# Self-attention heads in groups of 8, with even and odd heads on separate halves of the partitions

**Trace summary.** One profiled execution on the slowest core, in us unless ns is written; L12 is line 12 of the kernel. 1 busy time (PEld: TensorE's weight loads), 2 busy tenths in 40 slices (PEclk: granted clock), 3 DMA queues, 4 the chain that ended last, 5 costly groups with the idle time before them and its releaser, 6 DMA issues.

```text
span 1166.8 us, 25029 instructions
## 1 busy us (share of the span) xinstructions
PE 1094.3 (94%) x8258; PEld 935.1 (80%) x8258; DVE 621.8 (53%) x1682; ACT 657.3 (56%) x2470; POOL 327.2 (28%) x233
## 2 busy tenths in 40 slices
PE   4999999998799999889999999899999997976998
PEld 3888888886577777669999999688888886755997
DVE  4666556655565555565631212556566554666443
ACT  3767666765376766444444444466676664643443
POOL 1222222222677667210000000322222223311322
PEclk9999999999899999969999999899999999867999
DMA  5222212225100000000000000000000000100000
GB/s 200 72 55 72 72 54 54 72 72 189 72 1 1 0 0 0 1 1 1 1 1 1 1 1 1 1 2 1 0 0 0 0 1 7 56 1 1 9 9 19
DMA packets 40027, 32.09 MB, mean 28 GB/s; under 512 B 34450, under 2 KB 35748, under 8 KB 39332
## 3 DMA queue, kind: packets, MB, share of 16 engines
q1 hardware_dynamic: 39364, 27.49, 7.4%
q0 software_dynamic: 608, 3.88, 0.9%
HBM read 21.92 MB, written 9.44 MB: 27 GB/s over the span
## 4 chain that ended last, share of the span: by engine, by line
PE 88%; DVE 5%; issue 3%; ACT 2%; POOL 1%; DMA 0%; DVEq 0%; ACTq 0%; SPq 0%; POOLq 0%
PE PJ L359 10%; PE PJ L1355 10%; PE S L373 6%; PE MX L416 5%; PE S L378 5%; PE TP L386 5%; PE OV L403 3%; PE S L80 3%; PE OV L407 3%; PE S L82 3%; PE S L81 3%; PE OV L1590 3%; PE OV L752 3%; PE PJ L752 2%; PE TP L742 2%
## 5 line engine op out<-in xcount | busy, mean ns | idle before, releaser
L469 ACT ACTIVATE arena<-S,small 128x128 f32<-128x128 f32 x512 | 180.9, 366 | 159.9 <-DVE small L560 159.8
L652 POOL TENSOR_TENSOR arena<-arena,small 128x512 f32<-128x512 f32 x128 | 134.0, 1047 | 369.7 <-DVE small L566 369.7
L560 DVE TENSOR_REDUCE small<-S 128x4 f32<-128x512 f32 x128 | 88.1, 689 | 110.0 <-PE S L373 55.3
L359 PE MATMUL PJ<-XTs,wqkv 128*128 128x128 f32 x1024 | 139.2, 286 | 3.2 <-ACT XTv L502 1.3
L359 PEld LDWEIGHTS PJ<-XTs,wqkv 128*128 128x128 f32 x1024 | 129.6, 198 | 12.4 <-issue 1.8
L1355 PEld LDWEIGHTS PJ<-W,arena 128*128 128x128 f32 x1024 | 122.7, 192 | 5.0 <-ACT arena L1422 0.3
L1355 PE MATMUL PJ<-W,arena 128*128 128x128 f32 x1024 | 123.2, 275 | 0.0
L820 ACT ACTIVATE arena<-S,small 128x120 f32<-128x120 f32 x256 | 88.8, 359 | 50.5 <-DVE small L892 50.4
L554 DVE COPY arena<-PJ 64x512 f32<-64x512 f32 x128 | 109.8, 858 | 12.3 <-PE PJ L359 10.3
L469 ACT ACTIVATION_READ_ACCUMULATOR arena<-S,small 128x1 f32 x512 | 104.6, 204 | 0.0
L232 POOL TENSOR_TENSOR rstd<-st,consts 128x12 f32<-128x12 f32 (+1 forms) x12 | 19.7, 1644 | 275.5 <-DVE st L224 275.5
(11 more groups left out here) (279 smaller groups left out, 2351.2 us busy)
## 6 DMA issues: line engine op xcount, KB each, us to landing
v_scratch<-arena SPq DMA_DIRECT2D x16, 512.0 KB, 2.6
arena<-v_scratch SPq DMA_DIRECT2D x16, 512.0 KB, 4.2
W<-in_W SPq DMA_DIRECT2D x2, 2048.0 KB, 10.5
wqkv<-in_wqkv POOLq DMA_DIRECT2D x1, 1536.0 KB, 6.7
W<-in_w13T POOLq DMA_DIRECT2D x1, 1152.0 KB, 5.8
X<-in_x SPq DMA_DIRECT2D x1, 1024.0 KB, 4.9
out<-X SPq DMA_DIRECT2D x4, 256.0 KB, 2.2
ctxT<-in_ctxT SPq DMA_DIRECT2D x1, 960.0 KB, 10.1
```

Of the source, the lines that this page charges most:

```text
L359: ins = pe.matmul(bank[:, c * T:(c + 1) * T], w[:, chunk * 128:(chunk + 1) * 128], t.xT[p], start=True, stop=True)
L469: ins = act.activation(t.P[u][:, j * 128:(j + 1) * 128], m.S[u % 2][:, j * 128:(j + 1) * 128], ACT.Exp, bias=t.negmax[u][:, j:j + 1], accu ...
L560: v.tensor_reduce(t.negmax[u], m.S[u % 2][:, :].rearrange("p (j k) -> p j k", j=HU), AX.X, ALU.max, negate=True).then_inc(s["negmax_ready" ...
L652: po.tensor_tensor(P, P, t.inverse[u].unsqueeze(2).to_broadcast([128, HU, 128]), ALU.mult)\
```

**Starting point.**

| what | value |
|---|---|
| time, median of 3 runs | 1169.16 us (1167.46 to 1169.28) |
| span of the profiled execution | 1166.8 us |
| TensorE matmul busy | 1094.3 us (94%) |
| TensorE weight load busy | 935.1 us (80%) |
| VectorE busy | 621.8 us (53%) |
| ScalarE busy | 657.3 us (56%) |
| GpSimd busy | 327.2 us (28%) |
| TensorE's share of the chain that ended last | 88% |

**Reference program.**

```python
def _L0_attn_ref(x, wq, wk, wv, wo):
    xq = jnp.einsum('bsh,oh->bso', x, wq)          # the same for xk, xv
    # a plain reshape: head h holds tokens 8h to 8h+7, whose 1024 values
    # are cut into 16 rows of 64 each
    xq = xq.reshape(bsz, N_HEADS, seqlen, HEAD_DIM)
    ...
    scores = jnp.einsum('bhid,bhjd->bhij', xq, xk) * SCALE
    scores = jax.nn.softmax(scores, axis=-1)
    out = jnp.einsum('bhij,bhjd->bhid', scores, xv)
    out = out.reshape(bsz, seqlen, N_HEADS * HEAD_DIM)
    return jnp.einsum('bso,ho->bsh', out, wo)

def _L1_attn_ref(inputs, w_qkv, w_o):
    proj = jnp.einsum('bpv,havn->bhapn', inputs, w_qkv)
    q = proj[:, :, 0]; k = proj[:, :, 1]; v = proj[:, :, 2]
    scores = jnp.einsum('bhqn,bhkn->bhqk', q, k) * scale
    attn = jax.nn.softmax(scores, axis=-1)
    out = jnp.einsum('bhqk,bhkn->bhqn', attn, v)
    concat = out.transpose(0, 2, 1, 3).reshape(b, p, h * n)
    return jnp.einsum('bpi,ij->bpj', concat, w_o)
```

**Change tried.** Both attentions now work in two groups of eight heads per batch. Even heads have Q and K on partitions 0 to 63 and odd heads on 64 to 127; the score matmuls alternate between the halves, even heads into one PSUM bank and odd heads into the other. K of attention 1 loses its zeros. In attention 0, to bring heads to their half, the tokens of xT are reordered (even heads first), and a piece of Q or K is made by 16 matmuls of 64 weight columns and 64 moving columns instead of 4 of 128 and 128. A whole bank of values (eight heads) is evacuated at once, the copy of the transposed probabilities goes from ScalarE to VectorE, Q and K of attention 0 are evacuated by one instruction on 128 partitions instead of two on 64, and the order of work of the three engines is rewritten. The waits in `project` follow the new order of the two projection banks, and the GpSimd memset of K's zeros is gone. The core of the diff:

```diff
+GROUPS, HALVES = 2, 2
+
+
+def head(v, j, s):
+
+    return 2 * (HU * v + j) + s
...
-    t.Q = [ar[:, 0:2048], ar[:, 2048:4096]]
-    t.K = [ar[:, 4096:6144], ar[:, 6144:8192]]
+    t.Q = [ar[:, 0:1024], ar[:, 1024:2048]]
+    t.K = [ar[:, 2048:3072], ar[:, 3072:4096]]
     t.V = [ar[:, 8192:9216], ar[:, 9216:10240]]
     t.Vst = [ar[:, 10240:11264], ar[:, 11264:12288]]
     t.P = [ar[:, 12288 + 512 * i:12800 + 512 * i] for i in range(U)]
-    t.PT = [ar[:, 14336 + 512 * i:14848 + 512 * i] for i in range(2)]
-    t.OT = [ar[:, 15360 + 1024 * i:16384 + 1024 * i] for i in range(2)]
+    t.PT = [ar[:, 14336 + 512 * i:14848 + 512 * i] for i in range(U)]
+    t.OT = [ar[:, 16384 + 1024 * i:17408 + 1024 * i] for i in range(2)]
...
-PIECES = {0: [("q", 0), ("q", 1)], 1: [("k", 0)], 2: [("k", 1), ("v", 0)], 3: [("v", 1)]}
+PIECES = {0: [("q", 0), ("k", 0), ("q", 1), ("v", 0)], 1: [("k", 1), ("v", 1)]}
+BANK = {("q", 0): 0, ("k", 0): 1, ("q", 1): 0, ("v", 0): 1, ("k", 1): 0, ("v", 1): 1}
...
         w, done = (wq, s["q_proj"]) if kind == "q" else (wk, s["k_proj"])
-        for c in range(4):
-            chunk = 4 * g + c
-            ins = pe.matmul(bank[:, c * T:(c + 1) * T], w[:, chunk * 128:(chunk + 1) * 128], t.xT[p],
-                            start=True, stop=True)
+        if layer == 0:
+            for c in range(8):
+                for half in range(HALVES):
+                    ins = pe.matmul(bank[half * 64:half * 64 + 64, c * 64:c * 64 + 64],
+                                    w[:, (2 * c + g) * 64:(2 * c + g) * 64 + 64], t.xT[p][:, half * 64:half * 64 + 64],
+                                    start=True, stop=True)
+        else:
+            for c in range(4):
+                chunk = 4 * g + c
+                ins = pe.matmul(bank[:, c * T:(c + 1) * T], w[:, chunk * 128:(chunk + 1) * 128], t.xT[p],
+                                start=True, stop=True)
         ins.then_inc(done, 1)
 
-    def scores(b, p, u):
-        n = U * b + u
-        if u == 0:
+    def scores(b, p, v):
+
+        if v == 0:
             pe.wait_ge(s["q_ready"], 2 * (b + 1))
             pe.wait_ge(s["k_ready"], 2 * (b + 1))
-        need(pe, s["exp_done"], n - 1)
-        bank = m.S[u % 2]
-        if layer == 0:
+        need(pe, s["exp_done"], U * b + HALVES * v)
+        for j in range(HU):
+            pair = slice((HU * v + j) * 128, (HU * v + j + 1) * 128)
+            for half in range(HALVES):
+                rows = slice(half * 64, half * 64 + 64)
+                ins = pe.matmul(m.S[half][:, j * 128:(j + 1) * 128], t.Q[p][rows, pair], t.K[p][rows, pair],
+                                start=True, stop=True)
+                if j == HU - 1:
+                    ins.then_inc(s["scores_ready"], 1)
+
+    def transpose_probs(b, v):
+        for half in range(HALVES):
+            u = HALVES * v + half
+            n = U * b + u
+            pe.wait_ge(s["probs_ready"], n + 1)
+            need(pe, s["probsT_ready"], n - 1)
             for j in range(HU):
-                h = HU * u + j
-                ins = pe.matmul(bank[:, j * 128:(j + 1) * 128], t.Q[p][0:HD, h * 128:(h + 1) * 128],
-                                t.K[p][0:HD, h * 128:(h + 1) * 128], start=True, stop=True)
-        else:
-            for j in range(2):
-                pair = 2 * u + j
-                ins = pe.matmul(bank[:, j * 256:(j + 1) * 256], t.Q[p][:, pair * 128:(pair + 1) * 128],
-                                t.K[p][:, pair * 256:(pair + 1) * 256], start=True, stop=True)
-        ins.then_inc(s["scores_ready"], 1)
-
-    def transpose_probs(n, u):
-        pe.wait_ge(s["probs_ready"], n + 1)
-        need(pe, s["probsT_ready"], n - 1)
-        for j in range(HU):
-            ins = pe.transpose(m.TP[u % 2][:, j * 128:(j + 1) * 128], t.P[u][:, j * 128:(j + 1) * 128], m.ident)
-        ins.then_inc(s["probsT_in_psum"], 1)
-
-    def values(b, p, u):
-        n = U * b + u
-        pe.wait_ge(s["probsT_ready"], n + 1)
+                ins = pe.transpose(m.TP[half][:, j * 128:(j + 1) * 128], t.P[u][:, j * 128:(j + 1) * 128], m.ident)
+            ins.then_inc(s["probsT_in_psum"], 1)
+
+    def values(b, p, v):
+        n = GROUPS * b + v
+        pe.wait_ge(s["probsT_ready"], HALVES * (n + 1))
         need(pe, s["av_evac"], n)
-        if u == 0:
+        if v == 0:
             if layer == 0:
                 pe.wait_ge(m.v_load[p], 8 * (b - p) + 16)
             else:
                 pe.wait_ge(s["v_evac"], 2 * (b + 1))
-        PT, V = t.PT[u % 2], t.V[p]
+        V = t.V[p]
         for j in range(HU):
-            h = HU * u + j
-            if layer == 0:
-                for par in range(2):
-                    ins = pe.matmul(m.OV[par * 64:par * 64 + 64, j * 64:j * 64 + 64], V[:, h * HD:(h + 1) * HD],
-                                    PT[:, j * 128 + par * 64:j * 128 + par * 64 + 64], start=True, stop=True)
-            else:
-                par = j % 2
-                ins = pe.matmul(m.OV[par * 64:par * 64 + 64, (j // 2) * 128:(j // 2) * 128 + 128],
-                                V[:, h * HD:(h + 1) * HD], PT[:, j * 128:(j + 1) * 128], start=True, stop=True)
+            for half in range(HALVES):
+                h, PT = head(v, j, half), t.PT[HALVES * v + half]
+                if layer == 0:
+                    for par in range(2):
+                        col = (HALVES * j + half) * 64
+                        ins = pe.matmul(m.OV[par * 64:par * 64 + 64, col:col + 64], V[:, h * HD:(h + 1) * HD],
+                                        PT[:, j * 128 + par * 64:j * 128 + par * 64 + 64], start=True, stop=True)
+                else:
+                    ins = pe.matmul(m.OV[half * 64:half * 64 + 64, j * 128:(j + 1) * 128],
+                                    V[:, h * HD:(h + 1) * HD], PT[:, j * 128:(j + 1) * 128], start=True, stop=True)
         ins.then_inc(s["av_done"], 1)
 
...
     def slots(b, p):
...
+        scores(b, p, 0)
+        if not known_first(b):
+            transpose_probs(b - 1, 1)
+        if not known_last(b):
+            project(b + 1, 1 - p, "q", 0)
+            project(b + 1, 1 - p, "k", 0)
+        if not (isinstance(b, int) and b + 2 >= B):
+            transpose_tokens(b + 2, p)
+        if not known_first(b):
+            values(b - 1, 1 - p, 1)
+        if not known_last(b):
+            project(b + 1, 1 - p, "q", 1)
+            project(b + 1, 1 - p, "v", 0)
+        if layer == 0 and known_last(b):
+            context_keys_tensor(pe, m, 0)
+            context_keys_tensor(pe, m, 1)
+        scores(b, p, 1)
+        transpose_probs(b, 0)
+        if not known_first(b):
+            output(b - 1, 1 - p)
+        if not known_last(b):
+            project(b + 1, 1 - p, "k", 1)
+        values(b, p, 0)
+        if not known_last(b):
+            project(b + 1, 1 - p, "v", 1)
+        if layer == 0 and known_last(b):
+            context_keys_tensor(pe, m, 2)
+            context_keys_tensor(pe, m, 3)
 
...
     def take_q(b, p, g):
         act.wait_ge(s["q_proj"], 2 * b + g + 1)
+        bank = m.PJ[BANK["q", g]]
         if layer == 0:
-            for par in range(2):
-                src = m.PJ[g][par * 64:par * 64 + 64, :].rearrange("d (c h t) -> d c h t", c=4, t=8)
-                dst = t.Q[p][0:HD, :].rearrange("d (h r c t) -> d r c h t", h=H, r=2, c=8)[:, par, 4 * g:4 * g + 4]
-                ins = act.activation(dst, src, ACT.Copy, scale=scale)
+            src = bank[:, :].rearrange("d (c h t) -> d c h t", c=8, t=8)
+            dst = t.Q[p].rearrange("d (h r c t) -> d r c h t", h=8, r=2, c=8)[:, g]
         else:
-            ins = act.activation(t.Q[p][:, 512 * g:512 * g + 512], m.PJ[g][:, :], ACT.Copy, scale=scale)
-        ins.then_inc(s["q_ready"], 1)
+            src, dst = bank[:, :], t.Q[p][:, 512 * g:512 * g + 512]
+        act.activation(dst, src, ACT.Copy, scale=scale).then_inc(s["q_ready"], 1)
 
...
-    def take_probsT(n, u):
-        act.wait_ge(s["probsT_in_psum"], n + 1)
-        need(act, s["av_done"], n - 1)
-        act.activation(t.PT[u % 2], m.TP[u % 2][:, :], ACT.Copy).then_inc(s["probsT_ready"], 1)
+        act.activation(dst[:, 512 * g:512 * g + 512], m.PJ[BANK["v", g]][:, :], ACT.Copy).then_inc(s["v_evac"], 1)
 
...
     def slots(b, p):
...
+        exps(b, p, 0)
+        if not known_last(b):
+            take_q(b + 1, 1 - p, 0)
+        exps(b, p, 1)
+        if not (isinstance(b, int) and b + 2 >= B):
+            take_xT(b + 2, p)
+        if not known_last(b):
+            take_q(b + 1, 1 - p, 1)
+            take_v(b + 1, 1 - p, 0)
+        if layer == 0 and known_last(b):
+            context_keys_scalar(act, m, 0)
+            context_keys_scalar(act, m, 1)
+        exps(b, p, 2)
+        exps(b, p, 3)
+        if not known_last(b):
+            take_v(b + 1, 1 - p, 1)
+        if layer == 0 and known_last(b):
+            context_keys_scalar(act, m, 2)
+            context_keys_scalar(act, m, 3)
 
...
+        bank = m.PJ[BANK["k", g]]
```

(166 more changed lines are left out.)

**Predicted.** TensorE's own work was taken to bound both attentions; savings of 11 us in attention 0 and 21 us in attention 1, 32 together, less 2 us for waits and ends, gave 1139 us, range 1112 to 1164.

**After the run.** The kernel now needs 5.5% less time.

The kernel after takes 1104.59 us (median of 4 runs), the kernel before 1168.91 us: a ratio of 0.9447, with a 95% interval of 0.9432 to 0.9462. One of the four runs took 1123.71 us, at a lower granted clock (0.945 against 0.966), and is left out of the ratio. TensorE's mean granted clock is 0.966 in the profiles of both kernels, so the clock explains none of the gain.

A forecast was written before the change was run, and what follows sets the result against it.

The forecast's parts named there:

- TensorE bounds both self-attentions, so its own work counts: Both attentions: TensorE busy 49.92 of 50 us in attention 0, as close in attention 1; its own work sets the time.
- Scores will save 1.7 us per batch in attention 0 and 1.3 us in attention 1: Score matmuls overlapping on two row halves: 0.16 us each, 2.6 us per batch, from 4.3 and 3.9 us.
- The projections of attention 0 add 1.0 us per batch: Attention 0's Q and K pieces: sixteen small matmuls take 1.24 us against 1.00; four pieces add 1.0 us per batch.
- the sum: Over 16 batches: attention 0 saves 11 us, attention 1 saves 21 us, 32 us together, less 2 us for waits and ends.
- The softmax of about 5 us hides under 7 us of TensorE work: Each group: some 7 us of TensorE work hides a softmax of about 5 us, so few waits are expected.
- If the row halves don't overlap, about 1191 us: Strongest slower case: score matmul stays 0.27 us, attention 0 loses 16 us, attention 1 loses 6; chance of slower 0.09.

**Why the prediction was wrong.**

**The outcome and its cause.** The kernel went from 1168.91 to 1104.59 us. The main cause is that score matmuls on different 64-row halves of TensorE run at the same time: with all of them put on one half, and count, shape and order unchanged, the kernel took 1157.5 us, so the overlap is worth 53 of the 64 us. Eight heads of scores take 1.09 us with it and 1.98 us without.

**"TensorE bounds both self-attentions, so its own work counts": held.** Its busy time fell by 64.5 us, and the window of attention 0 is still 49.85 of 50 us full. With the copies of the transposed probabilities put back on ScalarE the kernel took 1106.6 us, so which engine makes them matters little.

**"Scores will save 1.7 us per batch in attention 0 and 1.3 us in attention 1": mechanism right, size too small in attention 0.** They saved 2.15 us there (4.33 to 2.18 us per batch) and 1.30 us in attention 1 (3.48 to 2.18; the prediction had 3.9 to 2.6, 0.4 us too much on both sides, as two of its four groups took 0.67 and 0.87 us and not 0.97). The estimate of 0.16 us per matmul was taken from a group of four values matmuls; it came out at 0.136 us. Here too a short group was priced high: in attention 1 four values matmuls took 0.59 us before and eight take 1.02 us after, so that four more cost 0.43 us. Over 16 batches of attention 0 that is 7 us missed.

**"The projections of attention 0 add 1.0 us per batch": this step failed.** They added 0.23 us (3.80 to 4.03 us per batch, summed over the four pieces), 0.77 us less than forecast. That is 12 us over 16 batches, of the 34 us by which the kernel was faster than the forecast of 1139 us. The price of a 64 by 64 matmul had been read from a group of eight, 0.62 us, and doubled to 1.24 us for sixteen. But a group's time has a fixed part, paid when the tile shape changes (how many contraction rows and output partitions a matmul uses), and this doesn't double. Sixteen took 0.98 to 1.04 us. Between groups of another shape, eight took 0.62 us and thirty-two (two pieces in a row) 2.01 us; by these two, a matmul costs 0.058 us and the fixed part is 0.16 us, an estimate. Some pieces also lie next to a group of their own shape and share the fixed part with it. The price of a change of shape was shown by itself as well: with two groups of different shape interleaved matmul by matmul, the same work took 2.40 us more per batch for 14 more changes, 0.17 us each, and where both had one shape it took no longer (2.78 us both times). The projections kept their price only thanks to overlap of the column halves (the two sets of 64 output partitions): ordered as eight on one half and eight on the other they took 1.67 to 1.78 us a piece, and the kernel 1145.5 us.

**What the sum left out.** The values got cheaper by the same fixed part, and the sum had no term for them, though their matmuls are only regrouped: as many and as large as before. In the timeline of the kernel before, the values of attention 0 came in four groups; two of them and what follows each:

```profile
186.98 0.69 PE L403 MATMUL OV<-arena 128*64 128x64 f32 x16
187.70 1.15 PE L373 MATMUL S<-arena 64*128 64x128 f32 x8
...
198.60 0.69 PE L403 MATMUL OV<-arena 128*64 128x64 f32 x16
199.21 2.05 PE L416 MATMUL MX<-w_o,arena 128*128 128x128 f32 x16
```

Four such groups took 2.56 us per batch; two groups of twice the length take 2.01 us after. That is 9 us over 16 batches of attention 0; in attention 1 (2.35 to 2.05 us) it is 5 us. Attention 0 went from 14 changes of shape per batch to 10, and several groups of equal shape now touch (values behind K, the second Q behind values), while attention 1 kept its 8.

**The sum again.** Attention 0, per batch: scores -2.15, values -0.55, projections of Q and K +0.23, transposes -0.16 (2.12 to 1.96), output -0.10, projection of V +0.20 (1.58 to 1.78), together -2.53 us. The averages over twelve batches give -2.41 us. The prediction had -0.7. Attention 1 fell by 1.38 us on average, where the prediction had 1.3. That this comes so close is partly luck: in one batch of each kernel, values and transposes fell by another 0.71 us (0.30 and 0.41), and everything else together rose by 0.59 us, 0.28 us of it the wait for VectorE's copy.

**"The softmax of about 5 us hides under 7 us of TensorE work": held.** The transposes of the probabilities waited for GpSimd, the last step of the softmax, once in attention 1, 0.2 us. One other wait is left in each batch of attention 1, 0.28 or 0.45 us for VectorE's copy of the transposed probabilities, 9.3 us in all, where the prediction took 2 us off for waits and ends.

**"If the row halves don't overlap, about 1191 us": they overlap.** Even without overlap the price was put too high: with all scores on one half the kernel took 1157.5 us, as the projections would still have cost next to nothing and the longer groups would still have saved.

**What to carry to other kernels.**

Where a matmul uses only 64 of the contraction rows, or only 64 of the output partitions, put its neighbour on the other half and alternate; here a group of eight took 1.09 us so, and 1.98 us on one half. The unit to check in a timeline is the start-to-start time of the group. When the price of a matmul is taken from a short group, subtract what the group pays for its change of tile shape before scaling: two group lengths, each between groups of another shape, give both parts (here 0.62 us for eight and 2.01 us for thirty-two). Put groups of equal tile shape next to each other, and don't interleave shapes.

**What the runs showed of the hardware.**

A change of tile shape between neighbouring matmuls cost about 0.17 us (2.40 us for 14), whereas alternation between halves of one shape was the cheapest order (1.09 us for a group of eight scores). And TensorE doesn't start matmuls strictly in order: with eight matmuls on one column half ahead of eight on the other, a values matmul started at 172.09 us while a projection matmul ahead of it in the program started at 172.14 us. The same was seen between row halves: in a score group ordered as four lower and four upper matmuls, the first upper one started at 171.83 us, ahead of three lower instructions. Such a group took 1.64 us, between 1.09 us for full alternation and 1.98 us for a single half, and the 0.34 us under 1.98 are about three of the 0.11 us steps at which instructions of one half follow each other. In both orders three instructions were passed over; whether TensorE can look further ahead wasn't measured.
